# Setup of a graph layer rebuilt: rows in 8 KB pieces, small loads issued by ScalarE, weights composed between normalised rows

## The diff under test

- `x` is loaded ahead of all else by the SyncE queue, in pieces of 8, 8, 8 and 1 rows; the last two pieces count on one semaphore.
- The nine loads of edge lists and the 13 of small weights are issued by ScalarE.
- VectorE takes the statistics of the first 8 rows ahead of its work on the edge lists, and the squares of the edge vectors (L1329, L1330) stand behind the statistics, ahead of the small row arithmetic.
- ScalarE takes the root of the edge lengths ahead of that of the variances. It normalises 16 rows in place of 15 and VectorE 9 in place of 10. The copies of the weight composition stand between those rows; `stage_idx` stands behind them.
- The normalised rows are written in the same pieces, VectorE's first. `heads(b)` waits for the rows that it reads.

```diff
-    ACT_NB = 3
+    XB = ((0, 8), (8, 16), (16, J))
+    PIECES = ((0, 8), (8, 16), (16, 24), (24, J))
+    XN_DONE = 16 * 2 * len(PIECES)
...
-        x_loaded = [sem(f"x_loaded{b}") for b in range(NB)]
+        x_loaded = [sem(f"x_loaded{b}") for b in range(len(XB))]
         raw_padded, raw_loaded, w_loaded = map(sem, ("raw_padded", "raw_loaded", "w_loaded"))
...
-            def load_x(b):
+            for b, (j0, j1) in enumerate(PIECES):
                 for p0, p1 in ((0, 112), (112, P)):
-                    sp.dma_start(x_sb[p0:p1, b * JB:(b + 1) * JB, :], x_rows[p0:p1, b * JB:(b + 1) * JB, :]).then_inc(x_loaded[b], 16)
-            load_x(0)
...
+                    sp.dma_start(x_sb[p0:p1, j0:j1, :], x_rows[p0:p1, j0:j1, :]).then_inc(x_loaded[min(b, 2)], 16)
...
             xn_rows = xn_dram.rearrange("(p j) d -> p j d", j=J)
-            for b in range(NB):
-                if b < ACT_NB:
+            for b in (2, 0, 1):
+                if b < 2:
                     sp.wait_ge(xn_ready_act, b + 1)
                 else:
-                    sp.wait_ge(xn_ready, b - ACT_NB + 1)
-                for p0, p1 in ((0, 112), (112, P)):
-                    sp.dma_start(xn_rows[p0:p1, b * JB:(b + 1) * JB, :], xn_sb[p0:p1, b * JB:(b + 1) * JB, :]) \
-                        .then_inc(xn_written, 16)
+                    sp.wait_ge(xn_ready, 1)
+                for j0, j1 in (PIECES[2:] if b == 2 else PIECES[b:b + 1]):
+                    for p0, p1 in ((0, 112), (112, P)):
+                        sp.dma_start(xn_rows[p0:p1, j0:j1, :], xn_sb[p0:p1, j0:j1, :]).then_inc(xn_written, 16)
             with nc.allow_non_contiguous_dma(reason="256 elements"):
...
+            act.wait_ge(raw_padded, 2)
+            act.wait_ge(attr_padded, 1)
+            full = G - 1
+            for raw, dram, c in ((dst_raw[:, :], dst, 1), (src_raw[:, :], src, 1),
+                                 (attr_raw[:, :, :].rearrange("p e m -> p (e m)"), attr.rearrange("e m -> (e m)"), 3)):
+                w = GE * c
+                rows_in = dram[0:full * w].rearrange("(p e) -> p e", e=w)
+                act.dma_start(raw[0:64, :], rows_in[0:64]).then_inc(raw_loaded, 16)
+                act.dma_start(raw[64:full, :], rows_in[64:full]).then_inc(raw_loaded, 16)
+                act.dma_start(raw[full:G, 0:LAST * c], dram[full * w:full * w + LAST * c].rearrange("(p e) -> p e", p=1)) \
+                    .then_inc(raw_loaded, 16)
+            for k, w in enumerate(names):
+                act.dma_start(wsm[:, k, :], t["L0_gnn_" + w]).then_inc(w_loaded, 16)
...
-            act.wait_ge(ln_steps, 1)
-            act.activation(ln_tmp[:, 3, :], ln_tmp[:, 2, :], ACT.Sqrt, scale=1.0 / D).then_inc(ln_steps, 1)
-            act.wait_ge(ln_steps, 3)
-            for b in range(ACT_NB):
-                for j in range(b * JB, (b + 1) * JB):
-                    ins = act.activation(xn_sb[:, j, :], x_sb[:, j, :], ACT.Identity, bias=ln_tmp[:, 0, j:j + 1],
-                                         scale=rstd2[:, j:j + 1])
-                ins.then_inc(xn_ready_act, 1)
...
+            pw = ps1[:, 0, :]
+            def left_factors():
+                act.wait_ge(w_mm, 1)
+                act.activation(lin_t[:, :], pw[0:M, 0:128], ACT.Copy).then_inc(w_copied, 1)
+            def products_of_weights():
+                act.wait_ge(w_mm, 2)
+                act.activation(tp_t[:, :, :].rearrange("p a b -> p (a b)"), pw[0:M, 128:384], ACT.Copy,
+                               scale=c_tp * c_lin * c_lin).then_inc(w_copied, 1)
+            def hidden_weights():
+                act.wait_ge(w_mm, 3)
+                act.activation(w_f[:, M:128], pw[:, 0:M], ACT.Copy)
+                act.activation(ba_t[:, :], pw[0:M, 128:256], ACT.Copy)
+                act.activation(d_t[:, 0:M], pw[0:M, 256:320], ACT.Copy)
+                act.activation(c_t[:, M:128], pw[0:M, 320:384], ACT.Copy).then_inc(w_copied, 1)
+            def message_weights():
+                act.wait_ge(w_mm, 4)
+                act.activation(w_f[:, 0:M], pw[:, 0:M], ACT.Copy, scale=c_tp)
+                act.activation(w_q[:, :], pw[:, M:128], ACT.Copy, scale=c_tp * SQ3)
+                act.wait_ge(consts_ready, 10)
+                act.activation(w_place[:, :], pw[:, 128:192], ACT.Copy, scale=c_tp * SQ3)
+                act.activation(w_v[:, :], pw[0:M, 192:256], ACT.Copy, scale=c_tp)
+                act.activation(w_sc[0:M, 0, 0:M], wsm[:, len(names) - 1, :], ACT.Copy, scale=c_lin)
+                act.activation(w_sc[M:128, 1, 0:M], wsm[:, len(names) - 1, :], ACT.Copy, scale=c_lin).then_inc(w_copied, 1)
+            act.wait_ge(ln_steps, 1)
+            act.activation(ln_tmp[:, 3, :], ln_tmp[:, 2, :], ACT.Sqrt, scale=1.0 / D).then_inc(ln_steps, 1)
+            left_factors()
+            act.wait_ge(ln_steps, 3)
+            for b, between in ((0, (products_of_weights, hidden_weights)), (1, (message_weights, None))):
+                for j in range(*XB[b]):
+                    ins = act.activation(xn_sb[:, j, :], x_sb[:, j, :], ACT.Identity, bias=ln_tmp[:, 0, j:j + 1],
+                                         scale=rstd2[:, j:j + 1])
+                    if j == XB[b][0] + 3:
+                        between[0]()
+                ins.then_inc(xn_ready_act, 1)
+                if between[1] is not None:
+                    between[1]()
...
+            def row_stats(b):
+                dve.wait_ge(x_loaded[b], 64 if b == 2 else 32)
+                for j in range(*XB[b]):
+                    ins = dve.bn_stats(ln_stats[:, j, :], x_sb[:, j, :])
+                ins.then_inc(ln_stats_ready, 1)
+            row_stats(0)
             dve.wait_ge(raw_loaded, 16 * 9)
...
-            for b in range(NB):
-                dve.wait_ge(x_loaded[b], 32)
-                for j in range(b * JB, (b + 1) * JB):
-                    ins = dve.bn_stats(ln_stats[:, j, :], x_sb[:, j, :])
-                ins.then_inc(ln_stats_ready, 1)
-            dve.wait_ge(ln_stats_ready, NB)
+            row_stats(1)
+            row_stats(2)
+            dve.wait_ge(edge_cols_taken, 6)
+            own(dve.tensor_tensor(edge_r[:, :, :], edge_tmp[:, :, :], edge_tmp[:, :, :], ALU.mult))
+            dve.tensor_reduce(edge_len[:, 0, :], edge_r[:, :, :], AX.X, ALU.add).then_inc(edge_len_steps, 1)
+            dve.wait_ge(ln_stats_ready, len(XB))
             own(dve.tensor_tensor(ln_tmp[:, 0, :], ln_stats[:, :, 1], ln_stats[:, :, 4], ALU.subtract))
...
                                      op0=ALU.mult, op1=ALU.mult).then_inc(ln_steps, 1)
-            for b in range(ACT_NB, NB):
-                for j in range(b * JB, (b + 1) * JB):
-                    ins = dve.tensor_scalar(xn_sb[:, j, :], x_sb[:, j, :], mean2[:, j:j + 1], rstd2[:, j:j + 1],
-                                            ALU.subtract, ALU.mult)
-                ins.then_inc(xn_ready, 1)
-            dve.wait_ge(edge_cols_taken, 6)
-            own(dve.tensor_tensor(edge_r[:, :, :], edge_tmp[:, :, :], edge_tmp[:, :, :], ALU.mult))
-            dve.tensor_reduce(edge_len[:, 0, :], edge_r[:, :, :], AX.X, ALU.add).then_inc(edge_len_steps, 1)
+            for j in range(*XB[2]):
+                ins = dve.tensor_scalar(xn_sb[:, j, :], x_sb[:, j, :], mean2[:, j:j + 1], rstd2[:, j:j + 1],
+                                        ALU.subtract, ALU.mult)
+            ins.then_inc(xn_ready, 1)
...
-            dve.wait_ge(xn_ready_act, ACT_NB)
-            dve.wait_ge(xn_ready, NB - ACT_NB)
+            dve.wait_ge(xn_ready, 1)
...
                 total = hstat[:, 0, b * JB * H:(b + 1) * JB * H]
+                dve.wait_ge(xn_ready_act, 1 if (b + 1) * JB <= XB[0][1] else 2)
                 own(dve.tensor_reduce(total, xh, AX.X, ALU.add))
```

More of the change, by code:

```diff
@@ L458, in _ @@
             sp.dma_start(bg_bc[:, :], t["L0_ffn_bg"].partition_broadcast(P)).then_inc(gate_loaded, 16)
-            sp.wait_ge(xn_written, 16 * 2 * NB)
+            sp.wait_ge(xn_written, XN_DONE)
             sp.wait_ge(edges_ready, 1)
@@ L543, in gather @@
                 staged, free = count(pool, RING * i + o + 1), count(pool, RING * i + o - RING + 1)
-                pool.wait_ge(xn_written, 16 * 2 * NB)
+                pool.wait_ge(xn_written, XN_DONE)
                 pool.wait_ge(main.idx, staged)
@@ L1027, in _ @@
                 stage_idx(0, k)
[L1029 to L1048, removed]
             def squares(b):
@@ L1141, in clear @@
                     act.activation(agg[:, k, :], zero[:, 0:1].to_broadcast([128, NW]), ACT.Copy).then_inc(agg_zeroed, 1)
-            act.wait_ge(xn_written, 16 * 2 * NB)
+            act.wait_ge(xn_written, XN_DONE)
             for k in (0, 1):
```

## The program it belongs to

```python
xn = _layernorm(x)                                   # rows, eps 1e-5
# gnn(xn): for every edge
r  = edge_vector / (norm(edge_vector) + 1e-12);  sh1 = sqrt(3) * r
s0, s1 = _lin(x0[src], x1[src], ls0, ls1)
h0, h1 = _lin(*_fctp(s0, s1, sh1, t1_00, t1_11, t1_01, t1_10), lh0, lh1)
act    = softmax(concat(leaky_relu(h0) @ lsc / 8, zeros(192)))
agg    = segment_sum(act * _fctp(h0, h1, sh1, t2_00, t2_11, t2_01, t2_10), dst)
# mix(xn): for every head of 32 features
k, v = head_layernorm(xn);  kv = k^T v / N;  mix = xn @ kv + xn
x = x + (xn + agg) + mix
# ffn(_layernorm(x)): top 2 of 8 experts, D 256, hidden 1024, gelu
x = x + ffn
```

## Where the time went without the edit

| what | value |
|---|---|
| median of 3 runs | 1171.77 us |
| profiled execution: its time / its span | 1171.59 us / 1169.8 us |
| PE, DVE, ACT, POOL busy | 1051.6 (90%), 765.1 (65%), 630.0 (54%), 640.8 (55%) us |
| 0 to 41 us: PE, DVE, ACT, POOL busy; DMA share; granted clock | 5.9, 27.4, 15.0, 7.4 us; 0.71; 0.78 |
| 41 to 82 us: the same | 24.5, 35.4, 8.8, 32.0 us; 0.33; 0.64 |
| 120 to 600 us: PE, POOL busy | 470.4, 368.2 us |
| gathers (L549), 416 | 422.6 us busy, first at 41.7 us, last at 603.2 us |

### Profiler output for the unedited kernel

How to read it: one execution, slowest core, us unless ns; L and a number is a source line. 1 busy time by engine, 2 the same in 40 slices (tenths; PEclk the granted TensorE clock), 3 DMA queues, 4 the chain that set the end, 5 groups by cost and what they waited for, 6 DMA issues and landing times.

```text
span 1169.8 us, 27115 instructions
## 1 busy us (share of the span) xinstructions
PE 1051.6 (90%) x8001; PEld 993.8 (85%) x8002; DVE 765.1 (65%) x1940; ACT 630.0 (54%) x1948; POOL 640.8 (55%) x700
## 2 busy tenths in 40 slices
PE   1366999999999999999998987799999999999993
PEld 1266999999999999999988975699999999999992
DVE  6887999999999999999995658333333333333330
ACT  3319555555555555555554760555555555555550
POOL 2484777777777777777751310344444444444431
PEclk8579999999999999999998988899999999999997
DMA  6532333333333333333320334483222222222224
GB/s 153 169 89 60 101 104 111 108 105 110 108 107 107 110 105 110 110 109 103 104 75 1 106 115 186 166 290 76 36 36 36 36 36 36 37 37 37 34 30 123
DMA packets 47379, 108.52 MB, mean 93 GB/s; under 512 B 13814, under 2 KB 24871, under 8 KB 45160
## 3 DMA queue, kind: packets, MB, share of 16 engines
q0 software_dynamic: 30720, 69.24, 24.0%
q1 hardware_dynamic: 16308, 37.47, 9.9%
q10 hardware_dynamic: 308, 1.28, 0.3%
HBM read 90.88 MB, written 20.27 MB: 95 GB/s over the span
## 4 chain that ended last, share of the span: by engine, by line
PE 46%; POOL 25%; issue 16%; DVE 6%; ACT 3%; DMA 2%; SPq 1%; POOLq 0%; DVEq 0%; ACTq 0%
POOL xg L549 24%; PE ps L950 17%; PE ps L964 16%; PE ps L800 3%; PE ps L853 1%; PE ps L849 1%; PE ps L934 1%; DMA x_sb<-in_x 1%; PE ps L878 1%; PE ps L692 1%; PE ps L850 1%; ACT xn_sb L1006 1%; DVE row_hot L1776 1%; PE ps L728 1%; DVE tile_hot L1779 1%
## 5 line engine op out<-in xcount | busy, mean ns | idle before, releaser
L549 POOL DMA_INDIRECT xg<-xn_rows,idx_st x416 | 422.6, 1016 | 173.1 <-issue 125.2
L800 PE MATMUL ps<-sel,xg 128*128 128x120 f32 x2496 | 300.7, 277 | 10.4 <-DVE agg L1550 8.8
L800 PEld LDWEIGHTS ps<-sel,xg 128*128 128x128 f32 x2496 | 286.3, 192 | 23.7 <-issue 18.9
L950 PEld LDWEIGHTS ps<-xst,w_st 128*128 128x128 f32 x1792 | 210.3, 193 | 5.6 <-issue 2.8
L950 PE MATMUL ps<-xst,w_st 128*128 128x128 f32 x1792 | 210.9, 276 | 2.3 <-ACT ht_sb L1259 1.7
L1259 ACT ACTIVATE ht_sb<-ps,b_cur 128x128 f32<-128x128 f32 x448 | 127.9, 369 | 156.4 <-PE ps L950 156.4
L964 PE MATMUL ps<-w_sb,ht_sb 128*128 x896 | 202.8, 379 | 0.8 <-DVE y_sb L1835 0.8
L619 POOL DMA_INDIRECT sum_rows<-y_sb,put_st x56 | 109.4, 1954 | 147.7 <-DVE y_sb L1838 139.1
L964 PEld LDWEIGHTS ps<-w_sb,ht_sb 128*128 128x128 f32 x896 | 166.7, 191 | 21.4 <-issue 1.2
L1104 ACT ACTIVATE e<-ps,neg_top 128x65 f32<-128x65 f32 x416 | 125.6, 320 | 57.5 <-DVE neg_top L1445 57.3
L1076 ACT ACTIVATE zt<-ps 128x512 f32<-128x512 f32 x104 | 62.8, 604 | 160.5 <-PE ps L713 160.5
(11 more groups left out here) (270 smaller groups left out, 1353.4 us busy)
## 6 DMA issues: line engine op xcount, KB each, us to landing
w_sb<-in_L_ffn_W SPq DMA_DIRECT2D x16, 1024.0 KB, 6.8
xg<-xn_rows,idx_st POOLq DMA_INDIRECT x416
x_sb<-in_x SPq DMA_DIRECT2D x5, 560.0 KB
xn_rows<-xn_sb SPq DMA_DIRECT2D x5, 560.0 KB
xn_t<-xn_rows SPq DMA_DIRECT2D x25, 112.0 KB
expert_in_rows<-xf_sb SPq DMA_DIRECT2D x12, 224.0 KB
sum_rows<-x_sb SPq DMA_DIRECT2D x12, 224.0 KB
out<-sum_rows SPq DMA_DIRECT2D x3, 560.0 KB
```

What stands on the lines that cost most here:

```text
L549: pool.indirect_dma_start(xg[:, s, tt, M:M + D], None, xn_dram, bass.IndirectOffsetOnAxis(ap=idx_st[:, s, tt:tt + 1], axis=0)).then_inc(ma ...
L800: mm = pe.matmul(ps3[:, s, col:col + n], xg[:, r, tt, lhs0:lhs0 + 128], sel[:, s, lo:lo + n], start=(tt == 0), stop=(tt == TG - 1))
L950: mm = pe.matmul(h_of(c), w1_st[:, s, kc, c, :], xst[:, s, kc, :], start=(kc == 0), stop=(kc == 1))
```

## Forecast, written ahead of the run

Bound first by VectorE's setup stream, behind it GpSimd's gathers. Savings of 7.3 us less 3 us for later lists leave 4.3 us: 1171.8 - 4.3 = 1167.5 us, range 1161 to 1173.

## Timing with the edit

About level: a run takes 0.2% more time than it did.

The changed kernel takes 1174.71 us (median of 38 runs, 1170.65 to 1181.13) against 1172.16 us before (median of 38 runs): the ratio is 1.002, with a 95% interval of 1.0012 to 1.0028. It is slower by about 2.5 us (1.4 to 3.3 us by that interval). The profiled execution took 1174.06 us, with a span of 1172.3 us; before it was 1171.59 and 1169.8 us.

What follows compares the result with a forecast made beforehand.

Steps and rivals of the forecast that it cites:

- the gathers carry a shift of the loop's start through to the end: GpSimd's gathers run almost back to back, 0.3 us between them; an earlier loop moves the stream and everything behind it equally.
- a later first gather is absorbed: GpSimd's 13.7 us wait for TensorE's first scatter would absorb a first gather a few microseconds later.
- VectorE still needs about 12 us from the landing of the lists to the row arithmetic: VectorE's setup: 8 of 25 statistics (2.7 us) move ahead, two passes over edge squares (2 x 1.45 us) come in.
- the work behind it shortens by 7.3 us: Behind the row arithmetic's start: squares gone (2.9 us), waits for root (1.91 us) and ScalarE's first squares (2.47 us) gone.
- the lists land 2 to 5 us later, 3 in the sum,: Edge lists land later because all of x is issued beside or ahead of them; VectorE pays this in full.
- strongest way to the other side: Lists land only with the last of x, near 20 us; 8 us of delay outweigh the 7.3 us, giving about 1173 us.

## Looking back

### Why the prediction was wrong

The main cause of the outcome: the change puts all of `x` on the DMA engines ahead of and beside the edge lists, so that the lists land 9.4 us later (21.36 us against 11.92 us), and VectorE, which has only eight statistics to do until then and stands idle for 11.12 us, pays this in full; the reordered work behind them saves 7.3 us. What is left is 2.15 us at the start of the edge loop (81.99 us against 79.84 us), and the kernel is slower by 2.5 us. With the loads of the change alone in the kernel before, the time rose by 10.9 us; with the lists alone issued by SyncE again, behind the first piece of `x`, the changed kernel took 1168.97 us and was faster than before (0.9973, 0.9959 to 0.9988).

The loads as a whole became neither faster nor slower: from 2 to 22 us the DMA engines moved 221 GB/s before and after (219 to 222 GB/s in the four other kernels that were run). Only their order changed, and with it the work that stands behind the last landing. Before, `x` came behind the lists, its last rows at 22.26 us, and 1.75 us of statistics were left ahead of the row arithmetic, as two rows of the kernel's chain of waits show:

```profile
10.23 12.01 DMA x_sb<-in_x
22.26 1.75 DVE ln_stats L1306 x5
```

After the change VectorE waits last for the lists, until 21.36 us, and 12.10 us of work stand between them and the row arithmetic.

- **That the gathers carry a shift of the loop's start through to the end** held for the change: 2.15 us at the first products were 2.65 us where the gather stream goes on and 2.5 us in the time (1.4 to 3.3 us). With the lists issued by SyncE the loop starts 3.4 us earlier and the median falls by 3.2 us (1.4 to 4.8 us). It did not hold in full where ScalarE issued the lists with the rest of `x` behind them: 5.3 us became 2.6 us (0 to 3.6 us), and why stays open.
- **That a later first gather is absorbed** by GpSimd's wait for the first scatter held: it came 9.7 us later, and that wait shrank from 13.7 to 7.2 us.
- **That VectorE still needs about 12 us from the landing of the lists to the row arithmetic** held: 12.11 us before, 12.10 us after. Eight statistics left this span and the two passes over the squares came in.
- **That the work behind it shortens by 7.3 us** (squares 2.9, the wait for the root 1.91, the wait for ScalarE's first squares 2.47) held: from the row arithmetic to the first products it takes 48.53 us in place of 55.81 us, which is 7.28 us less, and both waits are gone from the trace. The agreement to the last digit is in part luck: up to the first sum of squares (`hstat<-sq`) 7.74 us are saved, some 0.3 us of them by one row fewer for VectorE to normalise, and behind it 0.46 us are lost again.
- **That the lists land 2 to 5 us later, 3 in the sum,** is the step that failed. They landed 9.44 us later. The mechanism was right, all of `x` beside or ahead of the lists and VectorE paying in full, but the size was taken from no row. The trace of before had one: the last of `x` landed at 22.26 us there, 10.3 us behind the lists. With 9.44 in the place of 3, the same sum gives 1171.8 - 7.3 + 9.4 = 1173.9 us, or 1174.3 us from the 1172.16 us that the kernel before took in 38 runs, and 1174.7 was measured. The prediction had this case as its strongest way to the other side, lists that land only with the last of `x`, at 8 us and 1173 us; that 1173 us is the end of its range, and the sum went by 3 us.

The trace after the change shows how the lists were held up. These are its DMA queues between 8 and 10 us (packets, MB, share of 16 engines; q1 is SyncE's with `x`, q10 ScalarE's with the lists; a packet here is what the profile counts as one):

```profile
DMA packets 125, 0.53 MB, mean 265 GB/s; under 512 B 16, under 2 KB 16, under 8 KB 75
...
q1 hardware_dynamic: 65, 0.41, 78.3%
q10 hardware_dynamic: 60, 0.12, 23.4%
```

The two queues get about as many packets, but a row of `x` is a packet of 8 KB and a row of the lists one of 2 or 6 KB, so the lists get 0.12 of 0.53 MB; from 10 to 12 and from 12 to 14 us it is the same, with 59 and 57, then 56 and 57 packets. The Trainium skill says in its page "DMA: Bandwidth & Descriptors", section "Queues, rings and completion order", that each DMA engine goes round the queues that have work, a whole packet at a time; from 8 to 14 us this trace agrees, in the counts just given, if the page's packet, which it puts at some 9 to 17 descriptors, and the profile's are the same thing, which no run here shows. It says there too, under "Issuing engines are not separate DMA queues", that transfers issued by different engines run on the same 16 DMA engines; the trace agrees: with both queues at work the sum was 265, 227 and 270 GB/s in the three stretches from 8 to 14 us, where SyncE's queue alone had 274 GB/s from 2 to 4 us.

But turns are not all of it. From 6 to 8 us the lists' queue got one packet against 66. With `x` in packets of 4 KB the two queues got 129 and 51 packets from 8 to 10 us, and the lists landed only 1.9 us earlier; with the rest of `x` behind them in their own queue they landed 8.5 us earlier. So it is mostly what is issued ahead of them and beside them. How much of the delay is the size of the packets is not separated, since smaller packets also came in more transfers that were issued later.

### What to carry to other kernels

In this kernel the DMA engines were already busy, and a load put ahead of another or beside it delayed the other by nearly the time of its bytes, also when a second engine issued one of them. Some 2.56 MB more of `x` (20 rows on 125 partitions, 1 KB each) came in front of the lists or beside them; by an estimate from the 221 and 265 GB/s of the traces that is 9.7 to 11.6 us if all of it goes first, and the lists came 9.4 us later. The second queue shortened the issue, with the last piece of `x` issued by 4.5 us in place of 10.9 us, and gave the lists no priority. Before a load is moved, look for the transfer that the busiest engine waits for first, and keep it in front; here that is 1 MB of lists ahead of 2 MB of rows. An estimate of such a delay should be taken from bytes and rate in the trace before the sum is made, since a few microseconds of it can outweigh everything that the rest of the change gains.

### What the runs showed that was not expected

ScalarE issued its first list at 2.27 us in the changed kernel, but its queue shows no packet from 2 to 6 us, and one from 6 to 8 us against 66 of SyncE's queue. With the loads of the change alone in the kernel before it was the same, with one packet against 59. With only the first piece of `x` on SyncE's queue the lists, issued at nearly the same times, showed 65 packets from 4 to 6 us and 233 from 6 to 8 us. So in its first microseconds the second queue got far less than every other packet while the first had a long row of transfers waiting. It is not the number of these transfers alone: with `x` in 14 transfers of 4 KB packets, in place of 8 of 8 KB packets, the lists' queue had 25 packets from 4 to 6 us and 77 from 6 to 8 us. What decides it, no run here shows.
